# Transposed scores, exponentials straight from PSUM, and maxima from a product of their own

## What was changed

The full score product now puts keys on the rows and queries on the columns, so its exponential is already in the layout that the product with v takes, and the transposes and their copies go. The exponential needs the maximum of a column then, which no bias can give: a second, narrow product (32 rows, high parts only, "quad") gives scores by query, VectorE masks them and takes the maxima, TensorE transposes these, and DMAs put them as extra rows into the stacks, so the full product subtracts them. The mask comes into PSUM before the product: for one unit in four by a matmul with a diagonal matrix, for three by a ScalarE copy ("seed"). GpSimd adds the probabilities of the four key blocks, TensorE sums them over the rows with a matrix of ones, and VectorE inverts the 128x512 result. The layer norm's scaling moves from GpSimd to VectorE, the copy of v from VectorE to ScalarE. A slot is four units of one key block; a group has four slots, a batch element eight.

```diff
+            def quad(s):                                   # PE
+                wait(pe, max_taken, (n * TT + t) * G)
...
+                for j in range(G):
+                    mm = pe.matmul(ps_max[j][:, :], part_hi[f"q{g}"][rows, t * P:(t + 1) * P],
+                                   part_hi[f"k{g}"][rows, :], start=True, stop=True)
...
+            def unit(s, j):
+                if by_matrix(q):                           # q % 4 == 3
+                    pe.matmul(dst[:, :], mask_diag[:, :], maskT[:, k, :], start=True, stop=False)
+                else:
+                    wait(pe, seeded, seeds(q))
+                pe.matmul(dst[:, :], stacks[g][:KROWS, 1, j, k * P:(k + 1) * P], stacks[g][:KROWS, 0, j, :],
+                          start=False, stop=True, ...).then_inc(scores_done, 1)
...
+            for s in range(FIRST_SLOT, LAST_SLOT):         # PE
+                quad(s)
+                attend(s)
+                unit(s, 0)
+                turn_maxima(s)
+                turn_h(s)
+                job(s, 0)
+                unit(s, 1)
+                job(s, 1)
+                unit(s, 2)
+                job(s, 2)
+                unit(s, 3)
+                job(s, 3)
...
+                dve.tensor_tensor_reduce(masked_out[j % 2][:, :], ps_max[j][:, :], mask[:, t, :], 1.0, -3e38, ALU.add, ALU.max,
+                                         row_max[n % DT][:, t, j:j + 1]).then_inc(max_taken, 1)
...
+                dve.reciprocal(inv_sum[:, :], ps_max[0][:, :]).then_inc(inv_ready, 1)      # invert, once a group
...
+            for s in range(FIRST_SLOT, LAST_SLOT):         # DVE
+                maximum(s, 0)
+                maximum(s, 1)
+                low_part(s)
+                take_out(s)
+                maximum(s, 2)
+                invert(s)
+                maximum(s, 3)
+                normalize(s)
+                low_h(s)
+                split_maxima(s)
+                layer_norm(s)
...
+                act.activation(probsT[k][:, j, :], ps_prob[q % 2][:, :], ACT.Exp).then_inc(probs_ready, 1)
+                act.activation(ps_prob[q % 2][:, :], maskT[:, k, :].bitcast(fp32), ACT.Copy,
+                               scale=MASK_SCALE).then_inc(seeded, 1)
...
+                pool.tensor_tensor(sums[g][:, j, :], first, probsT[k][:, j, :], ALU.add).then_inc(added, 1)
```

More of the change, by code:

```diff
@@ L50, in gnn_attention @@
     G = P // HD
-    UNITS = HEADS * TT
-    GU = G * TT
+    GROUPS = DT * B
     SCALE = 1.0 / math.sqrt(HD)
-    LAG = 3
-    SB = 2
-    TB = 3
-    STEPS = 6
[L58 to L83, removed]
+    MROW = 3 * HD
+    KROWS = MROW + 2 * G
+    assert N == 512 and D == 256 and G == 4 and TT == 4 and DT == 2
+    SLOTS = 2 * TT
+    MAX_AHEAD = 5
+    PV_BEHIND = 2
+    FIRST_SLOT = -10
+    LAST_SLOT = SLOTS * (B + 1) + 4
+    JOBS = ("q0", "k0", "o0", "o1", "q1", "k1", "v0", "v1")
+    JOB_OF = {"q": 1, "k": 1, "o": -1, "v": 1}
+    WARM_UP = 40
+    STEPS = 6
     x_tiles = x.rearrange("b (t p) d -> b p t d", p=P)
@@ L200, in has, with has_group, job_at, job_before @@
             return 0 <= b < B
[L202 to L210, removed]
+        def has_group(n):
+            return 0 <= n < GROUPS
+        def job_at(s):
+            if s < FIRST_SLOT:
+                return None, 0
+            b, f = divmod(s, SLOTS)
+            j = JOBS[f]
+            b += JOB_OF[j[0]]
+            return (j, b) if has(b) else (None, 0)
+        def job_before(s):
+            for at in range(s - 1, FIRST_SLOT - 1, -1):
+                j, b = job_at(at)
+                if j:
+                    return j, b
+            return None, 0
+        def by_matrix(q):
+            return q < 2 or q % G == G - 1
+        def seeds(q):
+            return sum(not by_matrix(i) for i in range(q + 1))
+        def adds(n, k, j):
+            return (n * (TT - 1) + k - 1) * G + j + 1
         block = ctx.enter_context(nc.Block())
@@ new lines, in _ @@
+            pool.wait_ge(ident_ready, 1)
+            pool.affine_select(out=ident[:, :], in_=ident[:, :], compare_op=ALU.not_equal, fill=1.0,
+                               base=0, pattern=[[-1, P]], channel_multiplier=1).then_inc(ident_ready, 1)
+            pool.memset(minus_half[:, :], -0.5).then_inc(consts_ready, 1)
+            pool.wait_ge(consts_ready, 1)
+            inverse_deviation(0)
+            pool.memset(ones[:, :], 1.0).then_inc(consts_ready, 1)
+            for g in range(DT):
+                pool.memset(max_cols[g][:, :, :, :], 0.0).then_inc(consts_ready, 1)
@@ new lines, in _ @@
+            pool.memset(pick[:, :, :], 0.0).then_inc(pick_ready, 1)
+            for i in range(2):
+                pool.wait_ge(pick_ready, i + 1)
+                pool.affine_select(out=pick[:, :, :], in_=pick[:, :, :], compare_op=ALU.not_equal, fill=-1.0,
+                                   base=-i, pattern=[[-2, G], [0, N]], channel_multiplier=1).then_inc(pick_ready, 1)
+            pool.wait_ge(loaded["bv"], 16)
+            pool.tensor_copy(bv_wide[:, :, :],
+                             b_col["v"][:, :].unsqueeze(2).to_broadcast([P, DT, P])).then_inc(bv_wide_ready, 1)
@@ L309, in residual, with add @@
+            def add(n, k, j):
+                g = n % DT
+                wait(pool, probs_ready, (n * TT + k) * G + j + 1)
+                if k == 1:
+                    wait(pool, sums_done, n - 1)
+                    first = probsT[0][:, j, :]
+                else:
+                    wait(pool, added, adds(n, k - 1, j))
+                    first = sums[g][:, j, :]
+                pool.tensor_tensor(sums[g][:, j, :], first, probsT[k][:, j, :], ALU.add).then_inc(added, 1)
             def residual(b):
@@ L340, in _ @@
+            inverse_deviation(1)
+            for n in range(GROUPS):
+                for k in range(1, TT):
+                    for j in range(G):
+                        add(n, k, j)
+                    if n % DT == 0 and k == 2 and has(n // DT + 2):
+                        inverse_deviation(n // DT + 2)
+                if n % DT == 1:
+                    residual(n // DT)
         @block.tensor
@@ L370, in attend @@
-            def attend(b, g, k):
+                pe.transpose(ps_job[:, :P], ident[:, :], ident[:, :])
+            def quad(s):
+                n, t = divmod(s + MAX_AHEAD, TT)
+                if not has_group(n):
+                    return
+                b, g = divmod(n, DT)
+                wait(pe, job_hi[f"q{g}"], b + 1)
+                wait(pe, job_hi[f"k{g}"], b + 1)
+                wait(pe, max_taken, (n * TT + t) * G)
+                at, f = divmod(s - 1, SLOTS)
+                if f % TT == 1:
+                    wait(pe, inv_ready, (s - 1 - MAX_AHEAD) // TT + 1)
+                if f >= 6 and has(at + 2):
+                    wait(pe, h_taken[f - 6], at + 3)
+                if f % TT == 3 and has_group((s - 1) // TT + 1):
+                    wait(pe, max_rows_ready, (s - 1) // TT + 2)
+                for j in range(G):
+                    rows = slice(j * HD, (j + 1) * HD)
+                    mm = pe.matmul(ps_max[j][:, :], part_hi[f"q{g}"][rows, t * P:(t + 1) * P],
+                                   part_hi[f"k{g}"][rows, :], start=True, stop=True)
+                mm.then_inc(max_done, 1)
@@ L372, in attend, with guest @@
+            def guest(s, j):
+                n = (s + MAX_AHEAD) // TT
+                if has_group(n):
+                    wait(pe, max_taken, (s + MAX_AHEAD) * G + j + 1)
+            def attend(s):
+                n, k = divmod(s - PV_BEHIND, TT)
+                if not has_group(n):
+                    return
+                b, g = divmod(n, DT)
+                wait(pe, probs_ready, (n * TT + k + 1) * G)
                 if k == 0:
-                    for by in range(2):
-                        wait(pe, turn_taken[by], taken(b, (g + 1) * GU, by))
+                    wait(pe, attn_ready, n)
@@ L382, in attend @@
                     mm = pe.matmul(ps_attn[j * HD:(j + 1) * HD, :], v_sb[b % 2][:, k, h * HD:(h + 1) * HD],
-                                   probsT[g][:, j, k, :], start=(k == 0), stop=(k == TT - 1))
+                                   probsT[k][:, j, :], start=(k == 0), stop=(k == TT - 1))
+                mm.then_inc(attn_done, 1)
                 if k == TT - 1:
-                    mm.then_inc(attn_done[g], 1)
-            def split_products(dst, pairs, first=True, last=True):
-                todo = [(a, r) for (ah, al), (rh, rl) in pairs for a, r in ((ah, rh), (ah, rl), (al, rh))]
-                for n, (a, r) in enumerate(todo):
-                    mm = pe.matmul(dst, a, r, start=(first and n == 0), stop=(last and n == len(todo) - 1))
-                return mm
@@ new lines, in attend @@
+                    guest(s, 0)
+                    for j in range(G):
+                        mm = pe.matmul(ps_max[0][j * HD:(j + 1) * HD, :], ones[:, :], sums[g][:, j, :],
+                                       start=True, stop=True)
```

(96 more changed lines are left out.)

592 lines of the change are left out of this document (273 added, 319 removed).

## What the kernel has to compute

```
h = relu(layernorm(x))                        # x: 16 x 512 x 256
q, k, v = h@Wq+bq, h@Wk+bk, h@Wv+bv           # 8 heads of 32 columns
s = q k^T / sqrt(32) + (1 - adj) * -1e9       # 512 x 512 per head; adj is the same for all
out = x + softmax(s) v @ Wo + bo
```

## Where the time went without the edit

| engine | busy us (share) | work that matters here, mean of one |
|---|---|---|
| PE | 718.5 (97%) | ps_turn transposes L366 306.6 us in all; ps_scores L355 227.6 us; ps_attn L382 136.0 us |
| DVE | 630.8 (85%) | low parts L491 751 ns; L498 691 ns; L524 689 ns; L531 686 ns; bn_stats 419 ns, bn_aggr 169 ns; norm L582 402 ns |
| ACT | 616.0 (83%) | exponential L636 722 ns and its read of the sums 188 ns; high parts L656 670 ns |
| POOL | 220.7 (30%) | norm L306 1223 ns; residual L313 2393 ns |

### Its profile

One profiled execution on the slowest core, in us unless ns is written; L12 is line 12 of the kernel. 1 busy time (PEld: TensorE's weight loads), 2 busy tenths in 40 slices (PEclk: granted clock), 3 DMA queues, 4 the chain that ended last, 5 costly groups with the idle time before them and its releaser, 6 DMA issues.

```text
span 738.8 us, 16541 instructions
## 1 busy us (share of the span) xinstructions
PE 718.5 (97%) x5028; PEld 527.4 (71%) x5028; DVE 630.8 (85%) x1597; ACT 616.0 (83%) x1461; POOL 220.7 (30%) x271
## 2 busy tenths in 40 slices
PE   6889999999999999999999999999999999999997
PEld 5666777786677777677777677777677777677764
DVE  4798888898988888988898988888988888888874
ACT  2698888898888888888899888889888888888873
POOL 1305214152421615224151421515233161520211
PEclk8999999999999999999999999999999999999999
DMA  6555555453665545565454555545465453545601
GB/s 185 138 141 127 140 146 146 112 136 100 163 143 135 128 108 138 123 169 146 100 141 99 150 143 143 130 101 143 116 172 143 115 138 96 142 114 144 143 30 58
DMA packets 69142, 95.73 MB, mean 130 GB/s; under 512 B 9920, under 2 KB 35776, under 8 KB 69056
## 3 DMA queue, kind: packets, MB, share of 16 engines
q1 hardware_dynamic: 69056, 94.67, 51.3%
HBM read 19.14 MB, written 8.39 MB: 37 GB/s over the span
## 4 chain that ended last, share of the span: by engine, by line
PE 92%; ACT 2%; DVE 2%; issue 2%; DMA 1%; SPq 0%; ACTq 0%; DVEq 0%
PE ps_turn L366 28%; PE ps_job L391 24%; PE ps_scores L355 19%; PE ps_attn L382 17%; PE ps_job L425 2%; PE ps_job L405 2%; DMA mask<-in_adj_dram 1%; ACT probs L636 1%; DVE scores L473 1%; ACT probsT L645 0%; ACT parts L656 0%; DVE probsT L483 0%; DVE hT_lo L498 0%; PE ps_job L439 0%; SPq L217 0%
## 5 line engine op out<-in xcount | busy, mean ns | idle before, releaser
L636 ACT ACTIVATE probs<-scores,neg_max 128x512 f32<-128x512 f32 x512 | 369.5, 722 | 93.2 <-DVE neg_max L473 82.8
L473 DVE CUSTOM_DVE_ANT_0 scores<-ps_scores,mask 128x512 f32<-128x512 f32 x512 | 349.8, 684 | 69.3 <-PE ps_scores L355 60.0
L366 PE MATMUL ps_turn<-ident,probs 128*128 128x128 f32 x2048 | 306.6, 272 | 1.4 <-ACT probsT L645 1.4
L366 PEld LDWEIGHTS ps_turn<-ident,probs 128*128 128x128 f32 x2048 | 253.5, 140 | 47.2 <-ACT probs L636 2.7
L355 PE MATMUL ps_scores<-stacks 128*128 128x512 f32 x512 | 227.6, 445 | 2.9 <-DVE neg_max L473 2.6
L355 PEld LDWEIGHTS ps_scores<-stacks 128*128 128x128 f32 x512 | 96.2, 188 | 114.7 <-DVE neg_max L473 95.0
L645 ACT ACTIVATE probsT<-ps_turn 128x512 f32<-128x512 f32 x304 | 176.1, 579 | 0.3 <-PE ps_turn L366 0.3
L483 DVE COPY probsT<-ps_turn 128x512 f32<-128x512 f32 x208 | 142.6, 686 | 0.4 <-PE ps_turn L366 0.4
L382 PE MATMUL ps_attn<-probsT,v_sb 128*32 128x512 f32 x1024 | 136.0, 604 | 1.1 <-DVE probsT L483 1.1
L322 POOL COPY inv_wide<-row_inv 128x512 f32<-128x512 f32 x32 | 19.7, 616 | 257.8 <-DVE row_inv L515 257.8
L636 ACT ACTIVATION_READ_ACCUMULATOR probs<-scores,neg_max 128x1 f32 x512 | 96.2, 188 | 0.0
(11 more groups left out here) (68 smaller groups left out, 812.1 us busy)
## 6 DMA issues: line engine op xcount, KB each, us to landing
stacks<-parts SPq DMA_DIRECT2D x512, 128.0 KB, 2.5
y<-in_x_dram SPq DMA_DIRECT2D x16, 512.0 KB, 3.9
out_dram<-y SPq DMA_DIRECT2D x32, 256.0 KB, 2.9
x_in<-in_x_dram SPq DMA_DIRECT2D x15, 512.0 KB, 4.0
mask<-in_adj_dram SPq DMA_DIRECT2D x1, 1024.0 KB, 8.4
x_in<-in_x_dram SPq DMA_DIRECT2D x4, 128.0 KB, 2.4
wk_raw<-in_L_gnn_Wk_dram SPq DMA_DIRECT2D x1, 256.0 KB, 3.6
wq_raw<-in_L_gnn_Wq_dram SPq DMA_DIRECT2D x1, 256.0 KB, 3.8
```

The lines of the kernel that those rows point to most:

```text
L366: mm = pe.transpose(ps_turn[(b * UNITS + u) % TB][:, block_k], probs[:, u % SR, block_k], ident[:, :])
L473: dve.tensor_tensor_reduce(scores[:, u % SR, :], ps_scores[(b * UNITS + u) % SB][:, :], mask[:, u % TT, :], 1.0, 3e38, ALU.add, ALU.min, n ...
L636: act.activation(probs[:, u % SR, :], scores[:, u % SR, :], ACT.Exp, bias=neg_max[:, u:u + 1], scale=-1.0, accum_out=row_sum[:, u:u + 1]). ...
```

## Measured

The edit cost 17.2% of the run time.

The kernel went from 740.89 us to 867.11 us (865.83 to 870.61): the ratio is 1.172, with an interval of 1.169 to 1.176. The profiled execution's span is 864.7 us.

The account below looks back on a forecast made before the run. The prediction took VectorE to bind: two slots of about 8 us and six of about 4.8 make 45 us per batch element, 16 of them 720 us, plus about 55 us filling and draining: 775 us, 8 in 10 between 712 and 815.

Parts of the forecast that it names:

- The slot that holds it: The two slots per batch element with the wide reciprocal on VectorE: about 8 us each.
- wait for the last maximum behind the reciprocal: The reciprocal stands between two maxima; the next quad waits for the last, and TensorE's units and exponentials stop behind it.
- VectorE as the engine that binds throughout: VectorE needs 43 to 45 us per batch element, at least 690 to 720 us in all.
- masked maxima priced at 684 + 83 ns: On VectorE, 32 masked maxima per batch element at that price make 24.5 us.
- TensorE was held not to bind any more: TensorE loses the transposes, 306.6 us of its overlapping busy time, gets cheaper work and no longer binds.
- the other six slots of a batch element: Slots without the reciprocal: about 4.8 us each, making 45 us per element with the two of about 8 us.
- The norm: On VectorE, layer norm with low parts, outputs and normalization: about 11.7 us per batch element together.
- The second term that was too small: Filling before the first exponential, behind five slots of maxima, and draining at the end: about 55 us together.
- The strongest way to the other side: Wide reciprocal under 1 us, since most of 243 ns is fixed cost; slots at ScalarE's pace, 710 us; no separate chance.
- the pace of ScalarE alone: With a cheap wide reciprocal, slots run at ScalarE's pace of about 41 us per batch element, for 710 us.

## Afterwards

### Why the prediction was wrong

The direction was right and the size was not: 775 us was forecast, in a range up to 815 us, and 867.1 us measured. A slot here is four score products, an eighth of a batch element's work; the norm is the layer norm's scaling, now on VectorE, and its factors are the inverse deviations that GpSimd works out.

The main cause of the slowdown is that VectorE stops TensorE twice over, through the 3.35 us reciprocal between two maxima and through a norm that waits for GpSimd's factors, and that TensorE's clock often falls to 1.2 GHz behind these gaps. With both stalls out, the reciprocal replaced by a copy and the factors worked out earlier, the kernel took 768.4 us: 98.7 of the 126 us were gone. The rest is nearly all the start: in that version the first unit came at 57.5 us, against 26.6 us before the change, while the stretch from first to last unit was 692 us against 696.

- The reciprocal was priced at 3.3 to 4.3 us from the 128x16 one and took 3.35 us. The slot that holds it was put at about 8 us and took 7.55 us. Both held.
- That TensorE, taking its work in order, would wait for the last maximum behind the reciprocal held too: 55.1 us of waits, 32 times. VectorE as the engine that binds throughout did not hold: put at 43 to 45 us per batch element, it was busy 646.5 us, 40.4 per element, mainly since masked maxima priced at 684 + 83 ns start every 0.61 us when they follow each other. TensorE was held not to bind any more, without a term for its new work; it stayed the fullest engine, with 715 us, and with 674 us against VectorE's 564 once both stalls were out.
- The step that failed is the other six slots of a batch element, put at "about 4.8" us each. They took 5.80 us in the mean, 6 us more for each batch element, of which the slots with the reciprocal gave back 0.9; with shorter slots in the first and the last two elements, the stretch from first to last unit came out at 787 us instead of 720. With 4.8 us these slots fill up VectorE's 45 us, as if its work ran through and TensorE had neither more to do nor a lower clock.
- About half of the missing 1.0 us is the undisturbed pace. With the factors worked out earlier and eight unused products filling TensorE's gap, the six slots took 31.5 us, 5.26 each, at full clock. From the version with both stalls out, less work on TensorE, a unit moved ahead and an earlier take-out of the projections on VectorE each made the kernel slower (778, 784 and 790 us, against 768), so none of these waits alone sets that pace; what does stays open.
- The other half, 3.3 us per element in all, had no term in the forecast. Nearly all of it is 1.8 us in the two slots behind the reciprocal and 1.4 us in the slot with the late factors. The clock was 0.995 in the mean before the change and 0.917 after it. The slot behind the reciprocal took 5.44 us at full clock and 7.99 us with most of it at 1.2 GHz. Adding unused work in the gap took the kernel with the earlier factors from 851 to 820 us.
- The norm was priced at 402 ns as VectorE had it before. It took 890 ns in the mean, and 2.6 us for two tiles in one long slot. Its own length mattered little: with both stalls out it took 986 ns, and its long slot had gone from 6.51 to 5.21 us. What mattered was that VectorE waited 1.44 us for GpSimd's factors before it; with these worked out earlier and nothing else changed, that slot took 5.14 us.
- The second term that was too small: start and end were put at 55 us together and took 57.6 + 20.4 = 78 us. From the first maxima's product at 33.8 us to the first unit passed 23.9 us, with five slots of maxima ahead and the DMA of the maxima. With the stretch, this makes up the 90 us by which the profiled span exceeds the forecast.
- The strongest way to the other side, a cheap wide reciprocal, is out. Even with a copy in the reciprocal's place and the factors early the kernel took 768 us and not 710: the pace of ScalarE alone was not to be had.

### What to carry to other kernels

A forecast by each engine's sum of work is a floor; where three engines hand each other work in order through a few PSUM banks, add the waits at every hand-over, and look at what the gaps do to TensorE's clock. Two stalls of one engine do not add: taking out the reciprocal gave 44 us, the late factors 16 us, and both together 99 us, so take out all of them before judging one. Reducing a slow operation's columns (512 to 128: 851 to 797 us) or filling a gap with unused products (851 to 820 us) can be worth more than moving the work to an engine with idle time: the norm on ScalarE gave up what the earlier factors had gained (867 us), and the inverse there brought table loads (943 us).

### What the runs showed of the hardware

- VectorE's reciprocal took 243 ns for 16 columns, 953 ns for 128 and 3353 ns for 512: some 6.3 ns a column, where a copy of the same 512 columns took 686 ns in all. The Trainium skill ("VectorE: DVE Perf Modes", section "First, the fixed hardware budget") has the reciprocal as an iterative divide with a repeat count of 8; the trace agrees in so far as the whole instruction takes 4.9 times as long as the copy.
- Two of VectorE's operations with all operands in SBUF grew beside GpSimd's additions: norm from 402 ns before the change to 890 ns in the mean, and a 128x16 subtraction from 0.18 to 1.2 us. The masked maximum, which reads PSUM and SBUF, kept its 682 ns. With the additions cut to 16 columns norm took 543 ns. The Trainium skill ("GPSIMD Engine Reference", section "1. Specifications") has GpSimd's SBUF interfaces shared with VectorE, with contention for instructions that read two SBUF inputs or run in a two-port mode; the trace agrees.
- Adding work to TensorE can speed a kernel up: eight unused products in each gap behind the reciprocal, with no wait removed, took the version with the earlier factors from 851 to 820 us and its mean clock from 0.929 to 0.967. With 382 more matmuls for the masks the mean clock was 0.970 instead of 0.917 and the time 13 us less; there 230 us of ScalarE's copies went at the same time.
